# Graph attention with a residual norm on eight cores: another split of the comparisons between ScalarE and VectorE, and a residual that is loaded by an accumulating transfer

## The diff under test

The pattern by which ScalarE takes 3 or 2 heads becomes 3, 2, 3, 2, and the pattern of the last ten tiles has fewer threes. The bias is loaded into `xb` directly, in eight copies, and the core's own rows of x are added to it by a transfer from GpSimd's queue with `accum_op=ALU.add`; GpSimd's `tensor_tensor` for this and the buffer `bias_rows` are gone.

```diff
-ACT_HEADS = (3, 2, 3, 2, 3, 3, 2, 3)
+ACT_HEADS = (3, 2, 3, 2)
 FIRST_HEADS = (2, 2, 2, 2, 2, 2, 3, 3)
-LAST_HEADS = (2, 3) * 5
+LAST_HEADS = (2, 3, 2, 2, 3, 2, 2, 3, 2, 2)
...
             sp.wait_ge(masks_ready, OWN_AFTER)
-            sp.dma_start(xb[:, :, :], x_own.rearrange("(t p) k -> p t k", p=P)).then_inc(own_in, 16)
-            sp.dma_start(bias_rows[:, :], bias.rearrange("(a n) -> a n", a=1).to_broadcast([P, HF])).then_inc(own_in, 16)
+            sp.dma_start(xb[:, :, :], bias.rearrange("(a b n) -> a b n", a=1, b=1).to_broadcast([P, DT, HF])).then_inc(bias_in, 16)
...
-            gp.wait_ge(masks_ready, STEPS)
-            gp.wait_ge(own_in, 32)
-            gp.tensor_tensor(xb[:, :, :], xb[:, :, :],
-                             bias_rows[:, :].rearrange("p (a n) -> p a n", a=1).to_broadcast([P, DT, HF]),
-                             ALU.add).then_inc(xb_ready, 1)
+            gp.wait_ge(bias_in, 16)
+            gp.dma_start(xb[:, :, :], x_own.rearrange("(t p) k -> p t k", p=P), accum_op=ALU.add).then_inc(own_in, 16)
...
-            gp.wait_ge(xb_ready, 1)
+            gp.wait_ge(own_in, 16)
             residual(0)
...
-                dve.wait_ge(xb_ready, 1)
+                dve.wait_ge(own_in, 16)
                 dve.tensor_tensor(y[:, tiles, :], y[:, tiles, :], xb[:, tiles, :], ALU.add).then_inc(residual_done, 1)
```

More of the change, by code:

```diff
@@ L126, in gat_resnorm @@
         xb = sb("xb", [P, DT, HF])
-        bias_rows = sb("bias_rows", [P, HF])
         inv_den = sb("inv_den", [P, DT, HEADS])
@@ L198, in gat_resnorm @@
         epi = sem("epi")
-        xb_ready = sem("xb_ready")
+        bias_in = sem("bias_in")
         residual_done = sem("residual_done")
```

## The computation

```python
h_prime = (x @ weight.T).reshape(n, heads, f_out)          # n = 8192, 4 heads, 32 features
alpha_src = jnp.sum(h_prime * att_src, axis=-1)
alpha_dst = jnp.sum(h_prime * att_dst, axis=-1)
C = alpha_src[None, :, :] + alpha_dst[:, None, :]
adj_t = adj_matrix.T[..., None]
tau = adj_t * jnp.exp(jnp.maximum(0.2 * C, C))
att_weights = tau / jnp.sum(tau, axis=1, keepdims=True)
z = jnp.einsum('mnh,nhf->mhf', adj_t * att_weights, h_prime)
return layernorm(x + z.reshape(n, heads * f_out) + bias, axis=-1)
```

## Where the time went without the edit

| what | value |
|---|---|
| time, median of 3 runs | 247.93 us (247.35 to 248.3) |
| profiled execution, time / span | 247.06 us / 245.3 us |
| spans of the eight cores | 242.8 to 245.3 us |
| TensorE busy | 215.3 us (88%) |
| VectorE busy | 219.8 us (90%) |
| ScalarE busy | 205.2 us (84%) |
| GpSimd busy | 49.2 us (20%) |
| chain that ended last | ScalarE 63%, VectorE 12%, issue 10%, TensorE 8% |

### One profiled run, no edit

How to read it: one execution, slowest core, us unless ns; L and a number is a source line. 1 busy time by engine, 2 the same in 40 slices (tenths; PEclk the granted TensorE clock), 3 DMA queues, 4 the chain that set the end, 5 groups by cost and what they waited for, 6 DMA issues and landing times.

```text
span 245.3 us, 10782 instructions; the slowest of 8 cores (242.8 to 245.3 us)
## 1 busy us (share of the span) xinstructions
PE 215.3 (88%) x4823; PEld 208.2 (85%) x4823; DVE 219.8 (90%) x373; ACT 205.2 (84%) x231; POOL 49.2 (20%) x93
## 2 busy tenths in 40 slices
PE   0699987999999999987999999999999999949800
PEld 0646977999999999987999999999999999949800
DVE  0679999999999999899999999999799999895980
ACT  2067999799999999999999999999999999980120
POOL 2003122122202221211211332213220000004350
PEclk9999999999999999999999999999999999988975
DMA  4995868778796876878888786877862300000020
GB/s 77 281 335 55 50 46 63 60 49 55 49 56 50 60 54 46 56 55 49 58 53 47 53 59 51 59 54 53 54 52 30 90 5 3 3 4 0 5 64 21
DMA packets 13262, 14.52 MB, mean 59 GB/s; under 512 B 1568, under 2 KB 12192, under 8 KB 13216
## 3 DMA queue, kind: packets, MB, share of 16 engines
q0 software_dynamic: 9216, 8.39, 51.6%
q1 hardware_dynamic: 3712, 5.44, 7.7%
q10 hardware_dynamic: 288, 0.00, 0.1%
HBM read 38.47 MB, written 0.52 MB: 159 GB/s over the span
## 4 chain that ended last, share of the span: by engine, by line
ACT 63%; DVE 12%; issue 10%; PE 8%; DMA 3%; POOL 0%; SPq 0%; POOLq 0%; DVEq 0%; ACTq 0%
ACT masks L448 55%; ACT feat L455 6%; PE ps L357 3%; DMA feat<-in_xT 3%; DVE masks L532 3%; DVE x_max L636 2%; PE ps L394 2%; DVE masks L581 1%; ACT hs L461 1%; PE ps L369 1%; PE ps L403 1%; DVE d_rows L688 1%; DVE stats L735 1%; PE ps L390 1%; DVE hs L719 1%
## 5 line engine op out<-in xcount | busy, mean ns | idle before, releaser
L448 ACT ACTIVATE masks<-d_rows,s_all 128x1024 fp8e4<-128x1024 f32 (+1 forms) x167 | 172.1, 1116 | 0.1
L394 PE MATMUL ps<-feat,masks 128*128 128x66 f16 x2560 | 165.9, 194 | 0.3 <-issue 0.2
L403 PE MATMUL ps<-feat,adj 128*128 128x132 f16 (+1 forms) x1024 | 138.1, 217 | 0.5 <-issue 0.5
L394 PEld LDWEIGHTS ps<-feat,masks 128*128 128x128 fp8e4 x2560 | 130.8, 98 | 0.6 <-issue 0.5
L390 PE MATMUL ps<-feat,masks 128*128 128x132 f16 x512 | 114.4, 223 | 7.1 <-DVE masks L581 5.8
L581 DVE TENSOR_TENSOR masks<-masks,adj 128x1024 uint32<-128x1024 uint32 (+1 forms) x66 | 78.2, 1185 | 6.1 <-ACT masks L448 4.9
L532 DVE TENSOR_SCALAR masks<-d_rows,s_all 128x1024 fp8e4<-128x1024 f32 (+1 forms) x97 | 68.0, 724 | 0.7 <-ACT d_rows L469 0.7
L294 POOL DMA_DIRECT2D adj<-in_adj x64 | 38.7, 605 | 141.7 <-DMA adj<-in_adj 115.1
L403 PEld LDWEIGHTS ps<-feat,adj 128*128 128x128 fp8e4 x1024 | 65.8, 97 | 0.6 <-issue 0.6
L400 PE MATMUL ps<-feat,masks 128*128 128x66 f16 x512 | 57.9, 194 | 0.0
L390 PEld LDWEIGHTS ps<-feat,masks 128*128 128x128 fp8e4 x512 | 50.1, 98 | 8.1 <-DVE masks L581 6.4
(11 more groups left out here) (69 smaller groups left out, 63.1 us busy)
## 6 DMA issues: line engine op xcount, KB each, us to landing
adj<-in_adj POOLq DMA_DIRECT2D x64, 128.0 KB, 4.9
feat<-in_xT SPq DMA_DIRECT2D x8, 512.0 KB, 11.0
xb<-in_x_own SPq DMA_DIRECT2D x1, 512.0 KB, 3.7
out_rows<-hs SPq DMA_DIRECT2D x4, 128.0 KB, 1.8
w_nat<-in_w_nat SPq DMA_DIRECT2D x1, 64.0 KB, 2.7
w_ext<-in_w_t SPq DMA_DIRECT2D x1, 64.0 KB, 3.7
bias_rows<-in_bias SPq DMA_DIRECT2D x1, 64.0 KB, 4.1
att<-in_att_src ACTq DMA_DIRECT2D x1, 0.5 KB, 3.1
```

The lines of the kernel that those rows point to most:

```text
L394: pe.matmul(ps[:, t, (h - 1) * HALF:h * HALF], masks[:, slot, h, nodes], feat[:, jt, h, level * HALF:(level + 1) * HALF], start=False, sto ...
L403: mm = pe.matmul(ps[:, t, together:wide], adj8[:, jt % ADJ_RING, nodes], by_level[:, jt, level, 1, 0:own, :], start=False, stop=jt == NT - ...
L448: op = act.activation(masks[:, tile % RING, h, nodes], d_rows[:, h, nodes], ACT.Relu, bias=s_all[:, tile, h:h + 1], saturate=False)
```

## Measured

Slower: a run takes 7.3% more time than it did.

| | before | after |
|---|---|---|
| time, median of 4 runs | 247.67 us (247.35 to 248.3) | 265.9 us (265.77 to 266.93) |
| profiled execution, time / span of the slowest core | 247.06 / 245.3 us | 265.77 / 264.0 us |
| VectorE's comparisons | x97, 68.0 us | x104, 72.7 us |
| ScalarE's comparisons | x167, 172.1 us | x160, 165.0 us |
| TensorE busy | 215.3 us | 216.2 us |

The ratio is 1.0731, with a 95% interval of 1.0701 to 1.0762: 18.2 us slower. The forecast was 248.2 us with a range of 246.4 to 250.0 us, so the time lies far outside it. TensorE does the same work; it stands still for over 20 us.

The account below looks back on a forecast made before the run. The prediction took VectorE's readiness with the last masks as the bound: 4.6 us of added comparisons less 4.2 us of waits given back, 0 us for the loads, so about 0.4 us later, 248.2 us, range 246.4 to 250.0 us.

Parts of the forecast that it names:

- What sets the end: Near the end of the tile loop: the moment VectorE has the last masks ready counts; TensorE's work behind them is unchanged.
- The cost of the moved comparisons, 4.6 us on VectorE: Tile loop and last tiles: VectorE takes 7 full comparisons from ScalarE, each adding 0.66 us, 4.6 us in all.
- The waits given back, 4.2 of 4.9 us: Whole run: VectorE stops waiting for ScalarE, 4.9 us in seven waits; an early 0.7 us stays, about 4.2 us returns.
- The sum for the patterns, 0.4 us later: Comparison patterns: 4.6 us added less 4.2 us given back, so VectorE's last masks come about 0.4 us later.
- The other half of the change lies off the path ... I put it at 0 us.: Bias and accumulating loads before the epilogue: GpSimd had waits to spare and nothing reads the result until then, 0 us.
- The strongest way to slower, 250.3 us by waits that stay: Tile loop: about half of VectorE's waits stay through tile order while its 4.6 us is paid; about 250.3 us.

## Review

### Why the prediction was wrong

The cause of the 18.2 us is the new bias load. It reads one row of 512 bytes 1,024 times to fill eight copies on 128 partitions. On six of the eight profiled cores these reads were served at only 38 per us, the load took 26.1 to 28.5 us, and while it lasted the 16 KB transfers that, as argued below, bring TensorE its instructions stood still. TensorE used up what it had and stopped for 22.6 us on the slowest core of the profile. That the load is the cause is shown by three kernels: the new loads with the old comparison patterns took 273.06 us where the kernel before took 250.31 us; the same load with 1,024 different rows as its source took 250.66 us; with 128 rows read eight times each the kernel was not slower than before (ratio 0.9936).

Point by point:

- *What sets the end.* The prediction took the moment at which VectorE has the last masks ready. That held for the kernel before. After the change the stop of TensorE came first and set everything behind it.
- *The cost of the moved comparisons, 4.6 us on VectorE.* Right: its comparisons went from 68.0 to 72.7 us, 4.7 us more.
- *The waits given back, 4.2 of 4.9 us.* Right: in the kernel with the patterns alone VectorE waited 0.7 us for ScalarE, so 4.2 us came back.
- *The sum for the patterns, 0.4 us later.* The size was near, the sign was not. With the patterns alone the ratio was 1.0005 (0.9986 to 1.0025), but that time was set by cores at a granted clock of 0.86. On the cores above 0.95, as all were in the profile that the forecast started from, the spans became 1.3 us shorter in the mean, and the last masks came about 1.2 us earlier, not 0.4 us later. The kernel with the new patterns and the 128 rows, on a chip with few cores at the low clock, agrees: its ratio lies below 1 (0.9883 to 0.999). Both terms measured as forecast, so the sum lacks some 1.6 us that the runs don't explain. Also, 247.93 and 0.4 make 248.3 us, and the forecast said 248.2.
- *"The other half of the change lies off the path ... I put it at 0 us."* This is the step that failed. It asked only who reads `xb` and when. There the forecast was right: the first reader came at 245 us, long after the accumulating load. It did not ask what the new load does while it runs: not 0 but 18 us and more, as the load took 28.5 us and TensorE stopped for 22.6 us. The profile of the kernel before had only a hint, a load of 128 reads of the same row, 64 KB, that took 4.1 us beside 3.7 us for the 512 KB of x. It was issued 0.4 us behind that load on the same queue, so its time holds a wait for it and is no clean price; cut into eight loads of 128 reads issued 2.8 us apart, one landed after 2.9 us on six of the profiled cores.
- *The strongest way to slower, 250.3 us by waits that stay.* It did not happen; those waits went. The real way was none of those considered.

How the stop turns into the loss, on the profiled cores: 22.6 us of stop, less 3.4 us because TensorE's waits for masks shrank from 5.8 to 2.4 us (the mask engines worked on while it stood, and with the new patterns alone these waits were 3.8 us on one core), gives 19.2 us as an estimate; the slowest span grew by 18.7 us, that of core 0 by 21.2 us. The stop is shorter than the load because TensorE had instructions for 7.7 us when the load was issued. That is why a load of four copies in place of eight cost so much less than half in the profiled execution: the load took 14.6 us, the stop 5.8 to 9.7 us, and 5.6 us were lost. Two of its four runs, with cores at a granted clock of 0.84 to 0.85, lost about 13 us.

That the instructions were what TensorE lacked is read from three things, and not tested by itself: the idle time has no releaser; the 16 KB pieces of the queue that the profile calls "instruction", some 5 us apart elsewhere, have a gap from 185.5 to 216.1 us; and the stop follows this gap. On all 24 profiled cores of the three kernels with 1,024 or 512 reads of the row in one load, TensorE stopped 8.3 to 10.6 us after the last piece before the gap had started, and went on 2.2 to 3.3 us after the first piece behind it, whether that came at 197.7 or at 217.1 us. The pieces have a queue of their own. The Trainium skill, page "DMA: Bandwidth & Descriptors", section "Queues, rings and completion order", says that each DMA engine alternates between its queues, but only at the end of a packet, which may hold up to 64 descriptors. By that rule an instruction piece would have to wait for a packet that is under way. The trace agrees in so far as one load of 1,024 reads, 64 for each of the 16 engines if they are spread evenly, held the pieces for its whole length, and eight loads of 128 let some through even where they followed each other without a gap. That the packet's length is the reason was not tested by itself.

Why the one row is read so slowly is settled only in part. It is not the bandwidth (20 GB/s) and not the number or size of the reads, nor that a row is read eight times for a partition. What the DMA engines do meanwhile stays open: at the same rate their recorded busy share was 0.08 to 0.11 on core 0 after the change, and 0.81 to 1.01 on core 1 of the kernel with the new loads and the old patterns. Two rates were seen, 38 per us, and about 75 per us on cores 6 and 7 in the profiled execution. The sum of two neighbours at 38 is the rate of one at its best, and core 4's reads went up from 71 to 137 for each 2 us at 212 us, as those of core 5 ended (the last at 212.6 us, each core's times from its own start). This fits a limit of about 75 per us that two neighbouring cores share. It speaks against one in how a core makes its addresses, which the kernels do not exclude by themselves: the bias load has a step of zero from partition to partition, and the load of 128 rows has not. The Trainium skill, "HBM Reference", its first lines, says that a pair of cores shares one memory; the counts of cores 4 and 5 agree with that, and no run here shows it directly. Cores 6 and 7 don't fit: each read at 75 per us over nearly the same stretch of its own time (to 203.3 and 201.8 us). Why they did not share stays open.

### What to carry over

A load that copies one small row to many places is priced by its reads of that row and not by its bytes: here about 13 to 26 ns each. A small version in the trace gives a first price if nothing stands ahead of it on its queue: here 2.9 us for 128 reads, so 23 us for eight times as many, where 15.1 to 28.5 us were measured. And a load that nobody waits for may still stop an engine, since instructions come through the same DMA engines; a wait marked "issue" of more than a few us beside a slow transfer is its sign. If copies are needed, load one for each partition and repeat it on the chip, as the kernel before did in its addition (a load of 4.1 us).

### What was not expected of the hardware

- 1,024 reads of one 512-byte row took 26.1 to 28.5 us on six cores and 15.1 to 15.3 us on two, where 1,024 reads of different rows took 3.7 us before and 6.4 us in place of the bias load, and 1,024 reads of 128 rows 3.5 us.
- Around a slow load of 20 GB/s no 16 KB instruction piece came for 30.6 us. Behind a load of 512 such reads, which took 14.6 us, a second load on the same queue, of rows read once, landed only after 15.1 us.
- At the same 17 to 22 GB/s the recorded busy share of the DMA engines was a tenth on one core and 0.81 to 1.01 on another, so a low share does not show that other transfers get through.
- Cutting the load into eight parts 2.8 us apart helped six cores of the profiled execution entirely (2.9 us for each part) and two in part (8 us for each, and 8.0 and 6.3 us of stops in place of about 20); the kernel took 262.19 us, as its slowest core decides.
